# A gated cross-attention block with routed experts on eight cores: changes of order, 512-column expert products, and one softmax exponential as a power on GpSimd

## Chip, cores and metric

One Trainium2 chip, all eight NeuronCores, the same program on each with 4 of the 32 sequences. The metric is the device time of the slowest core in microseconds (us).

## What is computed

Input x is 32 sequences of 128 tokens by 128 features. With `LN` a layer norm:

```
x = x + tanh(g_xattn) * attention(LN(x), ctx, ctx, mask)   # 16 heads of width 8, biases on q, k, v and out
x = x + tanh(g_ffn)   * ffn(LN(x))
ffn(x):
  t = (x @ Wm + bm) in 8 slices of 16 features              # each token gives 8 rows of 16
  w = softmax(t @ expert_emb)                               # 16 experts, the best 2 are kept
  e = gelu(t @ W1[e] + b1[e]) @ W2[e] + b2[e]               # hidden width 64, all 16 experts are computed
  out = (sum of the kept experts, each by its w) @ Wo + bo
```

All is float32 at the interface; inside, some factors are split into bfloat16 parts.

## The kernel before, in words

A core holds its 4 sequences in two halves (g = 0, 1) of two sequences, 256 tokens each. Every engine has one instruction list written out by hand; an engine does its list strictly in order, and semaphores (`wait_ge`, `then_inc`) tie the lists together. "ACT" is ScalarE, "DVE" VectorE, "POOL" GpSimd, "PE" TensorE, "SP" the engine that issues the loads.

**Attention**, per sequence b. `peaks(b, i)` (PE, L892) computes scores of one quarter of the heads in bf16, `peak` (DVE, L413) reduces their maxima, `max_turn` (PE, L909) transposes them, `shift` (DVE, L421) makes the shift that is subtracted, `score_masks`, `scores`, `shifted` (PE, L917 to L951) build masked and shifted scores in four PSUM banks, `exps(b, h)` (ACT, L745) takes two exponentials of 128x1024, `values_sum` and `weights_sum` (PE, L962, L971) give numerator and denominator, `denominator` and `attended` (DVE, L460, L465) divide. The four score banks are single: masks of b+1 wait for `exps(b)`. Per half follow `attn_out` (PE, L974), `residual`, `ln2_bn`, `ln2_mean` (DVE, L470 to L484), `rstd` (POOL, L269: an add and a power of -0.5 on two columns), `ln2` (DVE, L486), `x2_turn`, `h_proj`, `logits` (PE, L984 to L1002), with ACT copying in between. `queries_apart(g)` (POOL, L289) makes four copies of the queries that `scores` reads, `quads_apart(g)` (DVE, L440) those that `peaks` reads.

**The weights W1** are prepared once: `w1_off` (ACT, L796), `w1_left` (POOL, L327), `w1_off` again (ACT, L800), `w1_stk` (POOL, L330). In ACT's list the two stand between `exps`: the first behind `exps(0)`, the second behind `exps(1)`, ahead of `exps(2)`. In POOL's list `w1_left` stands behind `residual_bias` (L314), which waits for `tbo` (DVE, L636).

**The gate** of half g, 128 x (16 rows x 16 experts) on all partitions: `peak_logit`, `logits_shift`, `gates_exp` (ACT, L815: Exp), `gate_sum`, `gate_inverse`, and beside it `best_ranks`, `top_rank`, `chosen`, `leave_out`, `second_ties`, `second_ranks` (mostly DVE, L491 to L544); then `gate_shares`, `share_parts`, `both` (POOL, L356 to L378), `gate_picked` (DVE, L547), `gates_turn` (PE, L1004), `gates_copy` (DVE, L556).

**The experts** are 32 units n, 16 for each half. Unit n is one slice f (16 features, 256 tokens) by one side s (8 experts): `first_product(n)` (PE, L1053) is 4 matmuls of 256 columns in bf16 into two PSUM banks, ACT takes one Gelu of 128x1024 (L840), `second_product(n)` (PE, L1073), issued two units later, is 4 matmuls of 256 columns in float32, each with a weight 32 columns wide. Two units fill one y bank (k = n // 2), which DVE adds a bias to and multiplies by the repeated gates: `biased` and `gated_held` for k = 0 to 9, `rep_copy` and `gated` after (L560 to L588). `repeat_gates(k)` (PE, L1018, 2 matmuls of 256 columns) stands behind the units that `REP_AT` (L59) names and waits for DVE's step k-2. Two pairs of PSUM banks take the first products in turn, so `first_product(n)` waits for Gelu n-2; `hid` has 5 buffers. In PE's list `behind(n)` (L1189) puts the second half's projections, `gates_turn` and `repeat_gates` between the products. In ACT's list `behind(n)` (L827) puts `h_split(1)` ahead of Gelu 7 and `gates_exp(1)` ahead of Gelu 11. Exp and Gelu stand in different activation tables, so each change between them is an `ACT_TABLE_LOAD`. The end is `sum_experts`, three projections, `finish` and the stores.

Of the kernel before, what the change touches and what calls it, by code (L numbers as in the profile page):

```python
# [16 lines left out]
ALU = mybir.AluOpType  # L17
# [60 lines left out]
def build(nc, x0, pack_a, pack_b, pack_c, pack_d, pack_e, mask_q, mask_k, w1, out):  # L78
    with ExitStack() as stack:
# [183 lines left out]
        def _(pool):  # L263
# [43 lines left out]
            for g in range(HALVES):  # L307
                queries_apart(g)
                values(g)
            pool.wait_ge(v_sb, HALVES)  # L310
            nc.gpsimd.memset(h_stk[H_STACK:P, :, :, :].rearrange("p g f n -> p (g f n)").bitcast(F32), 0.0).then_inc(h_zero, 1)
# [13 lines left out]

            pool.wait_ge(w1_off_ready, 1)
            nc.gpsimd.tensor_tensor(w1_left[:, :], w1_raw[:, :], w1_off[:, :], ALU.add).then_inc(w1_left_ready, 1)  # L327
            rstd(0, mv2, ve2, rs2, ln2_mv, ln2_ve, ln2_rs)
            pool.wait_ge(w1_off_ready, 2)
            nc.gpsimd.tensor_tensor(w1_stk[:, :], w1_left[:, :], w1_off[:, :], ALU.add).then_inc(w1_ready, 1)  # L330
# [54 lines left out]
            logits_shift(1)  # L385
            for g in range(HALVES):
# [11 lines left out]
        def _(dve):  # L398
# [215 lines left out]
            peak(0, 2)  # L614
            peak(0, 3)
# [113 lines left out]
        def _(act):  # L729
# [580 lines left out]
```

## Time and profile before

| | us |
|---|---|
| three runs | 114.14, 114.34, 115.39; median 114.34 |
| the profiled execution, its own time | 114.07 |
| span of its slowest core (core 0), first to last instruction | 112.3 |
| what lies around the span | 1.8 |
| busy: PE, DVE, ACT, POOL | 89.7, 68.5, 58.9, 46.2 |
| other cores' spans | 111.0 to 111.9 |

"Busy" is the time in which an engine worked; its share is an average over stages with different limits, so the stage has to be read. Times of rows are counted from the start of the span. Durations of neighbours on one engine overlap a little, because the next begins before the last one's end is written; where a pace matters, starts are subtracted.

### The profile page before, as it was taken

What the parts mean: (1) busy time and instruction counts of PE and PEld (TensorE: products, weight loads), DVE (VectorE), ACT (ScalarE), POOL (GpSimd) and SP (SyncE); (2) the same over time, 40 slices, a digit from 0 to 9 for tenths busy, and PEclk for the clock granted to TensorE, in tenths of its full rate; (3) what the DMA queues carried; (4) which work ended last, traced back from release to release, by engine and by line L of the source; (5) the groups of instructions that cost most, each with busy time, mean ns of one, the idle gap of its engine ahead of it and who ended that gap; (6) DMA issues with size and microseconds to landing.
All of it is one profiled execution on the core that took longest, in us unless ns stands there. A gap on an engine that the chain in (4) does not pass through costs nothing.

```text
span 112.3 us, 2676 instructions; the slowest of 8 cores (111.0 to 112.3 us)
## 1 busy us (share of the span) xinstructions
PE 89.7 (80%) x897; PEld 45.9 (41%) x897; DVE 68.5 (61%) x143; ACT 58.9 (52%) x76; POOL 46.2 (41%) x59
## 2 busy tenths in 40 slices
PE   4856988889969169707994989993999869999990
PEld 1315452224626004603873434551554334544570
DVE  0253868884382600495448959984798966795442
ACT  4122881081600460305249997799877727777610
POOL 6534999950006500390000356460048991340400
PEclk9997699999999966995579999999999999999999
DMA  1999910000000000000232001322000000000003
GB/s 14 210 292 315 297 47 3 0 10 4 0 0 6 3 0 0 6 3 0 88 91 66 0 6 53 89 65 82 0 0 0 6 0 0 0 6 0 0 6 93
DMA packets 4802, 5.22 MB, mean 46 GB/s; under 512 B 326, under 2 KB 4022, under 8 KB 4662
## 3 DMA queue, kind: packets, MB, share of 16 engines
q1 hardware_dynamic: 4646, 4.85, 15.0%
q10 hardware_dynamic: 144, 0.21, 0.7%
q8 instruction: 8, 0.13, 0.5%
q14 instruction: 4, 0.03, 0.1%
HBM read 3.98 MB, written 1.05 MB: 45 GB/s over the span
## 4 chain that ended last, share of the span: by engine, by line
PE 54%; issue 14%; DVE 12%; ACT 9%; POOL 3%; DMA 3%; DVEq 1%; ACTq 0%; POOLq 0%
PE psum L1086 13%; PE psum L1069 13%; PE psum L957 4%; PE psum L889 4%; DMA sb_a<-pack_a 3%; ACT hid L840 3%; PE psum L1034 3%; PE psum L938 3%; DVE q_quads L446 2%; DVE xn L409 2%; DVE m_sb L419 2%; POOL w_left L327 2%; ACT prob L751 2%; PE psum L876 2%; PE psum L993 2%
## 5 line engine op out<-in xcount | busy, mean ns | idle before, releaser
L840 ACT ACTIVATE hid<-psum 128x1024 f32<-128x1024 f32 x32 | 32.5, 1024 | 8.4 <-PE psum L1069 7.6
L1069 PE MATMUL psum<-h_stk,w_stk 128*128 128x256 bf16 x128 | 19.3, 275 | 2.5 <-ACT hid L840 2.5
L1086 PE MATMUL psum<-hid,sb_e 128*32 128x256 f32 x256 | 20.4, 390 | 0.0
L1069 PEld LDWEIGHTS psum<-h_stk,w_stk 128*128 128x128 bf16 x128 | 10.0, 97 | 15.6 <-issue 14.9
L751 ACT ACTIVATE prob<-psum 128x1024 f32<-128x1024 f32 x8 | 7.9, 1020 | 12.9 <-PE psum L948 12.9
L419 DVE TENSOR_REDUCE m_sb<-psum 128x4 f32<-128x512 f32 x16 | 10.6, 685 | 3.2 <-PE psum L906 3.2
L354 POOL TENSOR_TENSOR w_rep<-w_rep 128x512 f32<-128x512 f32 x7 | 9.1, 1318 | 8.4 <-DVE w_rep L587 6.1
L275 POOL TENSOR_SCALAR ve<-mv 128x2 f32<-128x2 f32 x4 | 0.9, 237 | 25.1 <-DVE mv L484 21.0
L889 PE MATMUL psum<-mask_kb,identb 128*128 128x512 bf16 x16 | 5.2, 434 | 3.7 <-ACT prob L751 3.6
L1086 PEld LDWEIGHTS psum<-hid,sb_e 128*32 128x32 f32 x256 | 5.2, 108 | 6.5 <-issue 5.8
L889 PE MATMUL psum<-mask_qb,identb 128*128 128x512 bf16 x16 | 6.3, 396 | 1.6 <-DVE m_sb L419 1.5
L293 POOL TENSOR_SCALAR q_diag<-q_full,sb_a 128x256 f32<-128x256 f32 x8 | 7.3, 929 | 0.1
L569 DVE TENSOR_TENSOR w_rep<-psum,prob 128x512 f32<-128x512 f32 x8 | 5.5, 687 | 2.9 <-PE psum L1034 2.9
L587 DVE SCALAR_TENSOR_TENSOR w_rep<-psum,sb_a,w_rep 128x512 f32<-128x512 f32 (+1 forms) x7 | 4.6, 672 | 3.3 <-PE psum L1086 3.2
L864 PE MATMUL psum<-sb_b,xn 128*128 128x128 f32 x8 | 1.8, 316 | 5.6 <-DVE xn L409 5.6
L906 PE MATMUL psum<-k_diag,q_quads 128*128 128x512 bf16 x16 | 6.2, 386 | 0.0
L1034 PE MATMUL psum<-gT,repb 128*128 128x256 bf16 x32 | 6.1, 273 | 0.0
L563 DVE TENSOR_SCALAR prob<-psum,sb_a 128x512 f32<-128x512 f32 x8 | 6.0, 745 | 0.1
L463 DVE RECIPROCAL rden<-psum 128x128 f32<-128x128 f32 x4 | 3.8, 951 | 2.6 <-PE psum L957 2.6
L938 PE MATMUL psum<-q_diag,k_full 32*128 32x512 f32 x32 | 5.3, 742 | 0.0
L957 PE MATMUL psum<-prob,v_blk 128*32 128x128 f32 x128 | 5.2, 312 | 0.0
L317 POOL TENSOR_TENSOR x<-x_sb,tbo 128x256 f32<-128x256 f32 x1 | 0.7, 737 | 10.4 <-DVE tbo L636 10.4
(134 smaller groups left out, 153.2 us busy)
## 6 DMA issues: line engine op xcount, KB each, us to landing
sb_e<-pack_e SPq DMA_DIRECT2D x1, 1032.0 KB, 11.0
w_raw<-w SPq DMA_DIRECT2D x1, 512.0 KB, 8.3
sb_d<-pack_d SPq DMA_DIRECT2D x1, 384.0 KB, 7.3
h_scr<-h_part SPq DMA_DIRECT2D x2, 192.0 KB, 2.0
h_stk<-h_scr SPq DMA_DIRECT2D x1, 384.0 KB, 3.6
h_stk<-h_scr SPq DMA_DIRECT2D x1, 288.0 KB, 3.8
mask_qi<-mask_q SPq DMA_DIRECT2D x1, 256.0 KB, 4.8
sb_c<-pack_c SPq DMA_DIRECT2D x1, 256.0 KB, 5.9
```

Of the source, the lines that this page charges most:

```text
L293: nc.gpsimd.tensor_scalar(q_diag[:, g * SEQ:(g + 1) * SEQ, j, :], q_full[:, g, :].rearrange("p (b n) -> p b n", n=S), col(C_HEAD + j), Non ...
L354: nc.gpsimd.tensor_tensor(z[:, g, 0, f, :], z[:, g, 0, f, :], z[:, g, 1, f, :], ALU.add).then_inc(z_sum, 1)
L419: nc.vector.reduce_max(m_sb[:, b, i, 0:IN_QUAD], peak_bank[k % 2].rearrange("p (j n) -> p j n", n=S), AXX).then_inc(m_ready, 1)
L751: nc.scalar.activation(prob[:, b % PROB_BUFS, 2 * h:2 * h + 2, :].rearrange("p i n -> p (i n)"), psum[:, 2 * h:2 * h + 2, :].rearrange("p ...
L840: nc.scalar.activation(hid[:, n % HID_BUFS, :], psum[:, slot:slot + 2, :].rearrange("p k n -> p (k n)"), ACT.Gelu).then_inc(hid_sb, 1)
L889: mm(dst[:, :], identb[:, :], mask_tile[:, b, :].unsqueeze(1).broadcast_to([P, IN_QUAD, S]), start=True, stop=False, skip_group_check=True)
L906: mm(peak_bank[k % 2], q_quads[:, g, i, first:first + S], k_diag[:, b, :, :].rearrange("p j n -> p (j n)"), start=False, stop=True, skip_g ...
L938: mm(score_bank[i], k_full[rows, g, first:first + S], q_diag[rows, b, :, :].rearrange("p j n -> p (j n)"), start=False, stop=False, skip_g ...
L957: last = mm(dst[c * 32:(c + 1) * 32, :], factor(c, j), prob[:, b % PROB_BUFS, c, j * S:(j + 1) * S], start=(j == 0), stop=(j == IN_QUAD - 1))
L1034: last = mm(rep_bank(k)[:, odd * N:(odd + 1) * N], repb[:, first:first + P], gT[:, g, pair, :], start=True, stop=True)
L1069: last = mm(bank[2 * (n % 2) + k // 2][:, k % 2 * N:(k % 2 + 1) * N], w1_stk[:, tile * P:(tile + 1) * P], h_stk[:, g, f, :], start=True, s ...
L1086: last = mm(y_bank[k % 2][t * 32:(t + 1) * 32, n % 2 * N:(n % 2 + 1) * N], at["w2"][:, tile * 32:(tile + 1) * 32], hid[:, n % HID_BUFS, t ...
```

## The change

It makes these edits; all else stays.

1. **W1 earlier.** ACT does both `w1_off` directly behind `v_copy(1)`, ahead of `exps(0, 0)`. POOL does `queries_apart(0)`, `values(0)`, `w1_left`, `values(1)`, `w1_stk`, `queries_apart(1)`; the rest of its list moves up behind these. `tbo`, `tbf` and `pickb` (DVE) are done among the early `peak`s.
2. **Attention order.** PE and DVE lists of the later sequences change as shown: `shifted(b)` directly behind `scores(b)` or one `peaks`, `denominator(0)` behind `shift(2)`, `ln2(0)` behind `attended(2)`, `residual(1)` with its statistics ahead of `peak_logit(0, 1)`. `attn_out(1)` writes another PSUM region (`out_psum`) and stands ahead of the units.
3. **Second half's projections earlier**: `x2_turn(1)` behind unit 2 (was 6), `h_proj(1)` behind 4 (was 6), `logits(1)` behind 6 (was 8), `h_split(1)` ahead of Gelu 5 (was 7).
4. **512-column units**: a unit is now half a side of a pair of slices. `first_product` is 2 matmuls of 512 columns; `second_product(k)` is 4 matmuls of 512 columns for two units at once, issued behind unit 2k+3.
5. **The power**: `gates_exp(1)` on ACT goes; POOL computes e to the power of `lg_sh` (128x256) behind `logits_shift(1)`.

```diff
-            for g in range(HALVES):
-                queries_apart(g)
-                values(g)
+            queries_apart(0)
+            values(0)
+            pool.wait_ge(w1_off_ready, 1)
+            nc.gpsimd.tensor_tensor(w1_left[:, :], w1_raw[:, :], w1_off[:, :], ALU.add).then_inc(w1_left_ready, 1)
+            values(1)
+            pool.wait_ge(w1_off_ready, 2)
+            nc.gpsimd.tensor_tensor(w1_stk[:, :], w1_left[:, :], w1_off[:, :], ALU.add).then_inc(w1_ready, 1)
+            queries_apart(1)
...
+            def gates_power(g):
+                t = gates[g]
+                pool.wait_ge(shift_ready, g + 1)
+                powers = [P, SEQ * FH * EXPERTS]
+                nc.gpsimd.tensor_tensor(t["ex"][:, :, :].rearrange("p a e -> p (a e)"), col(C_E).broadcast_to(powers),
+                                        t["lg_sh"][:, :, :].rearrange("p a e -> p (a e)"), ALU.pow).then_inc(ex_ready, 1)
...
             logits_shift(1)
+            gates_power(1)
...
             peak(3, 0)
+            peak(3, 1)
+            shift(2)
             denominator(0)
             attended(0)
-            shift(2)
-            peak(3, 1)
...
             ln2_mean(0)
-            ln2(0)
             denominator(2)
             attended(2)
+            ln2(0)
+            denominator(3)
+            attended(3)
             h_parts(0)
             low(0, h_part, h_left, h_mid, h_low)
+            residual(1)
+            ln2_bn(1)
+            ln2_mean(1)
             peak_logit(0, 1)
             logits_shift(0)
             best_ranks(0)
             top_rank(0, 1)
-            residual(1)
+            ln2(1)
             chosen(0, 1)
...
             v_copy(1)
+            act.wait_ge(w1_in, 16)
+            nc.scalar.activation(w1_off[:, :], w1_raw[:, :], ACT.Copy, scale=col(C_W1A)).then_inc(w1_off_ready, 1)
+            act.wait_ge(w1_left_ready, 1)
+            nc.scalar.activation(w1_off[:, :], w1_left[:, :], ACT.Copy, scale=col(C_W1B)).then_inc(w1_off_ready, 1)
             exps(0, 0)
...
             exps(3, 0)
+            exps(3, 1)
             act.wait_ge(x2T_ps, 1)
             nc.scalar.copy(x2T[:, 0, :], turn_bank[:, 0:N]).then_inc(x2T_sb, 1)
-            exps(3, 1)
...
-                if n == 7:
+                if n == 5:
                     h_split(1, turn_bank)
-                if n == 11:
-                    gates_exp(1)
...
             def first_product(n):
-                for k in range(SIDE_TILES):
+                for k in range(2):
+                    tile = s * SIDE_TILES + 2 * (n % 2) + k
+                    last = mm(bank[2 * (n % 2) + k], w1_stk[:, tile * P:(tile + 1) * P], h_stk[:, g, pair, :].rearrange("p f n -> p (f n)"),
...
             def second_product(k):
+                pe.wait_ge(hid_sb, 2 * k + 2)
                 for t in range(SIDE_TILES):
+                    tile, slot = s * SIDE_TILES + t, (2 * k + t // 2) % HID_BUFS
+                    last = mm(y_bank[k % 2][t * 32:(t + 1) * 32, :], at["w2"][:, tile * 32:(tile + 1) * 32],
+                              hid[:, slot, t % 2 * 2 * N:(t % 2 + 1) * 2 * N], start=True, stop=True)
...
             scores(1)
             peaks(3, 0)
+            shifted(1)
+            peaks(3, 1)
             values_sum(0)
-            shifted(1)
+            max_turn(2)
             weights_sum(0)
...
-            if n >= Y_LAG:
-                second_product(n - Y_LAG)
+            if n > Y_LAG and n % 2 == 1:
+                second_product((n - Y_LAG) // 2)
```

## Rows read from the trace of the kernel before

**Rows 1.** The page's slices: granted clock of PE, 40 equal slices of 2.8 us
```profile
PEclk9997699999999966995579999999999999999999
```
**Rows 2.** Busy time by stage: start:end, length, engines' busy us (instructions), clock, DMA share, GB/s
```profile
17.00:36.90 19.90, 17.93 (x204) 7.70 (x202) 12.71 (x23) 5.19 (x6) 9.22 (x12) 1.00 0.01 3
36.90:60.40 23.50, 15.00 (x172) 8.98 (x172) 10.99 (x22) 8.70 (x13) 4.74 (x5) 0.78 0.11 30
60.40:78.40 18.00, 14.86 (x154) 7.32 (x154) 14.18 (x33) 16.01 (x18) 7.43 (x12) 1.00 0.16 46
91.50:106.70 15.20, 15.20 (x181) 7.58 (x184) 10.23 (x15) 10.57 (x11) 5.24 (x5) 1.00 0.00 1
106.70:112.30 5.60, 2.83 (x32) 2.12 (x24) 1.97 (x5) 0.42 (x2) 0.00 (x0) 0.98 0.17 50
```
**Rows 3.** ACT in order of time, attention: start, length, instruction, idle before it
```profile
38.14 1.15 ACT L800 ACTIVATE w_off<-w_left,sb_a 128x1024 bf16<-128x1024 f32 x1 [7.26 <-POOL w_left L327]
39.19 1.92 ACT L751 ACTIVATE prob<-psum 128x1024 f32<-128x1024 f32 x2
```
**Rows 4.** PE in order of time, attention
```profile
30.77 1.03 PE L889 MATMUL psum<-mask_kb,identb 128*128 128x512 bf16 x4
40.34 1.93 PE L889 MATMUL psum<-mask_kb,identb 128*128 128x512 bf16 x4 [3.32 <-ACT prob L751]
50.59 0.63 PE L864 MATMUL psum<-sb_b,xn 128*128 128x128 f32 x2 [3.63 <-DVE xn L409]
53.06 1.94 PE L957 MATMUL psum<-prob,v_blk 128*32 128x128 f32 x32
57.37 1.10 PE L957 MATMUL psum<-prob,sb_d 128*32 128x128 f32 x32
```
**Rows 5.** POOL and DVE in order of time, where they meet
```profile
47.58 2.12 POOL L330 TENSOR_TENSOR w_stk<-w_left,w_off 128x1024 bf16<-128x1024 f32 x1
47.72 2.61 DVE L409 TENSOR_SCALAR xn<-x,mv,rs 128x128 f32<-128x128 f32 x2 [1.43 <-POOL rs L277]
64.11 0.60 DVE L409 TENSOR_SCALAR xn<-x,mv,rs 128x128 f32<-128x128 f32 x2
73.28 1.42 POOL L317 TENSOR_TENSOR x<-x,tbf 128x256 f32<-128x256 f32 x2
74.22 0.76 DVE L506 SCALAR_TENSOR_TENSOR tie<-lg_sh,sb_e 128x256 f32<-128x256 f32 x1
```
**Rows 6.** ACT in order of time, from the first Gelu to Gelu 13
```profile
60.39 7.39 ACT L840 ACTIVATE hid<-psum 128x1024 f32<-128x1024 f32 x7
74.26 1.28 ACT L817 ACT_TABLE_LOAD   x1
75.55 0.42 ACT L817 ACTIVATE ex<-lg_sh 128x256 f32<-128x256 f32 x1
75.99 1.28 ACT L840 ACT_TABLE_LOAD   x1
77.28 2.94 ACT L840 ACTIVATE hid<-psum 128x1024 f32<-128x1024 f32 x3
```
**Rows 7.** PE in order of time, one unit with repeated gates, and the last units
```profile
81.10 0.61 PE L1069 MATMUL psum<-h_stk,w_stk 128*128 128x256 bf16 x4
81.54 0.38 PE L1034 MATMUL psum<-gT,repb 128*128 128x256 bf16 x2
81.86 0.64 PE L1086 MATMUL psum<-hid,sb_e 128*32 128x256 f32 x8
82.43 0.61 PE L1069 MATMUL psum<-h_stk,w_stk 128*128 128x256 bf16 x4
105.21 0.61 PE L1086 MATMUL psum<-hid,sb_e 128*32 128x256 f32 x8
105.64 0.61 PE L1104 MATMUL psum<-w_rep,sb_e 128*32 128x256 f32 x8
```
**Rows 8.** DVE in order of time, the second half's gate
```profile
79.44 0.69 DVE L569 TENSOR_TENSOR w_rep<-psum,prob 128x512 f32<-128x512 f32 x1 [2.29 <-PE psum L1034]
85.84 0.75 DVE L563 TENSOR_SCALAR prob<-psum,sb_a 128x512 f32<-128x512 f32 x1
93.03 0.69 DVE L569 TENSOR_TENSOR w_rep<-psum,v_blk 128x512 f32<-128x512 f32 x1
```
**Rows 9.** One line's instructions on POOL: min/median/max ns; first and last start
```profile
L277 POOL TENSOR_TENSOR rs<-ve,sb_a x4: 713/720/723, 6.2 to 63.2; 128x2 f32<-128x2 f32 x4
L275 POOL TENSOR_SCALAR ve<-mv x4: 222/228/268, 5.8 to 62.8; 128x2 f32<-128x2 f32 x4
```

More of the change, by code:

```diff
@@ L324, in _ @@
                 residual_bias(g, x2[:, g, :], x_of[g], tbo, xn_ready, xb_ready)
[L326 to L330, printed above, removed]
             pool.wait_ge(e_in, 16)
             nc.gpsimd.tensor_copy(repb[:, :], at["rep"]).then_inc(repb_ready, 1)
+            rstd(0, mv2, ve2, rs2, ln2_mv, ln2_ve, ln2_rs)
             ranks = at["rank"].unsqueeze(1).broadcast_to(TK)
@@ L472, in residual @@
                 dve.wait_ge(xb_ready, g + 1)
-                nc.vector.scalar_tensor_tensor(out=x2[:, g, :], in0=turn_bank[:, 0:N], scalar=tgx[:, 0:1], in1=x2[:, g, :],
+                nc.vector.scalar_tensor_tensor(out=x2[:, g, :], in0=out_psum(g), scalar=tgx[:, 0:1], in1=x2[:, g, :],
                                                op0=ALU.mult, op1=ALU.add).then_inc(x2_ready, 1)
@@ L977, in attn_out @@
                     pe.wait_ge(shifts_ready, SEQS)
-                else:
-                    pe.wait_ge(lg_sb, g)
                 for b in range(SEQ):
-                    last = mm(turn_bank[:, b * D:(b + 1) * D], attnT[:, g, b * S:(b + 1) * S], at["wo"], start=True, stop=True)
+                    last = mm(out_psum(g)[:, b * D:(b + 1) * D], attnT[:, g, b * S:(b + 1) * S], at["wo"], start=True, stop=True)
                 last.then_inc(wo_ps, 1)
@@ L986, in x2_turn @@
                 pe.wait_ge(x2_ready, g + 1)
+                if g == 1:
+                    pe.wait_ge(lg_sb, 1)
                 halves_turn(g, x2n, turn_bank, x2T_ps)
@@ L1050, in unit @@
                 g, r = n // UNITS, n % UNITS
-                return g, 2 * (r // 4) + r % 2, r // 2 % 2
+                return g, slice(2 * (r // 4), 2 * (r // 4) + 2), r // 2 % 2
             def first_product(n):
-                g, f, s = unit(n)
+                g, pair, s = unit(n)
                 if n == 0:
@@ L1066, in first_product, with second_product @@
                     pe.wait_ge(h_stk_in[g], 16)
-                for k in range(SIDE_TILES):
-                    tile = s * SIDE_TILES + k
-                    last = mm(bank[2 * (n % 2) + k // 2][:, k % 2 * N:(k % 2 + 1) * N], w1_stk[:, tile * P:(tile + 1) * P], h_stk[:, g, f, :],
+                for k in range(2):
+                    tile = s * SIDE_TILES + 2 * (n % 2) + k
+                    last = mm(bank[2 * (n % 2) + k], w1_stk[:, tile * P:(tile + 1) * P], h_stk[:, g, pair, :].rearrange("p f n -> p (f n)"),
                               start=True, stop=True)
                 last.then_inc(pre_ps, 1)
-            def second_product(n):
-                g, f, s = unit(n)
-                k = n // 2
-                pe.wait_ge(hid_sb, n + 1)
+            def second_product(k):
+                s = k % 2
+                pe.wait_ge(hid_sb, 2 * k + 2)
                 if k == 0:
@@ L1171, in _ @@
             scores(2)
+            shifted(2)
             values_sum(1)
-            shifted(2)
+            max_turn(3)
             weights_sum(1)
-            max_turn(3)
             score_masks(3)
             scores(3)
+            shifted(3)
             attn_out(0)
-            shifted(3)
             values_sum(2)
             weights_sum(2)
+            values_sum(3)
             x2_turn(0)
+            weights_sum(3)
             h_proj(0)
-            values_sum(3)
             logits(0)
             first_stacks()
-            weights_sum(3)
+            attn_out(1)
             def behind(n):
-                if n == 1:
-                    attn_out(1)
+                if n == 2:
+                    x2_turn(1)
+                if n == 4:
+                    h_proj(1)
                 if n == 6:
-                    x2_turn(1)
-                    h_proj(1)
-                if n == 8:
                     logits(1)
```

39 lines of the change are left out of this document (14 added, 25 removed).

## The prediction, made before the result was known

> **What bounds the kernel now.** I read the granted clock over the span first [rows 1], then busy time by stage [rows 2], then PE and ACT in order of time through the attention, then the same around the unit loop. Three stretches have different limits.
>
> From 36.9 to 60.4 nothing is busy: PE works 15.0 of 23.5 us at a mean clock of 0.78 [rows 2]. Two waits make it. PE stands 3.32 us ahead of the masks of the last sequence, for exponentials which start only at 39.19 because ACT's list has the second w_off in front of them, at 38.14, after 7.26 us of waiting for POOL [rows 3, 4]. PE stands 3.63 us again at 50.59 for xn, whose two short instructions took 2.61 us beside POOL's 2.12 us w_stk, and 0.60 us at 64.11 [rows 4, 5]. After both waits PE runs at the lower of its two levels, 1.2 GHz: slices at 0.6 and 0.5 [rows 1], four masks in 1.93 us against 1.03, one values_sum in 1.94 against 1.10 for its sister at full clock [rows 4].
>
> From 60.4 to 78.4 ACT binds, 16.0 of 18.0 us [rows 2], of which a round trip to Exp and back: 74.26 to 77.28, that is 3.0 us [rows 6].
>
> From 78.4 PE binds, 15.20 of 15.20 us in the later part [rows 2]. A unit with repeated gates lasts 1.33 us (81.10 to 82.43 [rows 7]): first product 0.44, gates 0.32 and second product 0.57 from start to start. A Gelu with its gap takes 1.06 (7.39 / 7 [rows 6]). After the last second product, 5.6 us of tail [rows 2].
>
> **The change, part by part.** The sum is made against the profiled execution (span 112.3, time 114.07, which is 0.3 under the median of the runs).
>
> *W1 earlier.* Gone: the 3.3 us wait, since exps(2) then stands behind nothing but scores(2); and w_stk away from xn: 2.61 - 0.60 = 2.0 us. With the waits goes the low clock: masks 0.9, the scores behind them 0.8 and attn_out 0.2; and between 50.6 and 57.4 values_sum 0.8 and h_proj, logits and first_stacks, which I put together at 1.9 (about half of their time). That is 1.9 + 2.7. Sum of gains 3.3 + 2.0 + 1.9 + 2.7 = 9.9. I bound the clock terms from 0 (another wait keeps the clock low) to 4.6.
> Paid: ACT's two w_off (1.15 each) fit ahead of the first exponential, for which ACT waits idle. POOL's w_left now runs from about 18.5 to 20.7, just on quads_apart(1), which reads and writes SBUF like xn: I expect it to end 0.95 us later, and the first scores with it (bounds 0, if it isn't held, and 2.1, the whole w_left). queries_apart(1) ends about 27.8, ahead of scores(2) at about 33. SP's only dependent, the row of ones that waits for the cleared h_stk, has 20 us of slack.
>
> *Attention order.* values_sum(3) now waits for attended(2), since they share a bank, while DVE has put denominator(2) ahead of ln2(0): 0.85 us given back. DVE does residual(1) and its statistics (0.5 + 0.5 + 0.35 and semaphore gaps, 1.9 in all) ahead of peak_logit(0); the Exp of half 0 waits for that, and the Gelu table behind it: 1.9 us given back at this point, though the second half gains from it. Bounds of the two: 0 to 2.8.
> First Gelu: 60.4 - 9.9 + 0.95 + 0.85 + 1.9 = 54.2 us, 6.2 earlier.
>
> *To Gelu 12.* Before, Gelu 0 to Gelu 12 is 60.4 to 78.2, 17.8 us [rows 6]. The table trip goes, -3.0 us. But first products 0 and 1 are now done by 51.1 and PE waits to 55.3 for Gelu 0: 4.2 us, longer than the two waits after which the clock was low. So units 2 to 4 run at 1.2 GHz with x2_turn and the first second product among them; at twice their length they run past Gelu's pace by about 1.3 us. h_split(1) is moved, not added. PE's own pace is now 0.86 (4 matmuls of 512 columns, which start some 0.215 apart, the spacing of the four masks at full clock [rows 4]) + 0.97 for the pair's second product (0.43 from start to start at 256 columns without a change of kind [rows 7], twice that, and one change at 0.11) = 1.83 us a pair, under Gelu's 2.13: no wait. Net gain -3.0 + 1.3 and, from the earlier place of the projections, -0.8: 2.5 us. Gelu 12 starts at about 69.5.
>
> *From Gelu 12 on.* PE's pair with repeated gates costs 1.83 + 0.44 = 2.27 against 2.66: -0.39 for each of 10 pairs, if PE still bound. It does not at first: DVE does. By hand the second half's logits reach DVE's best_ranks(1) at 68.5, when POOL has begun the power at 67.85. best_ranks has two SBUF inputs; beside POOL it took 0.76 us instead of 0.41 and ended after POOL's instruction [rows 5]. xn was held for all of w_stk. So I take it that best_ranks(1) waits until the power is over, at E = 67.85 + X. Behind it in DVE's list stand top_rank, biased(4), gated_held(0), for which repeat_gates(2) waits, and so units 14 and on. From E the list runs without a hole: 2.5 us to gated_held(1), then what lasted from 79.44 to 86.6 before (7.15 us [rows 8]), then 4.15 to biased(9) (5.65 before, less the 1.45 that a wait took), gated_held(8) at 1.0 more, with 0.6 for gate_picked beside POOL, and from there PE's pace, 12.3 us to the end of the last second product against 13.66 before (93.03 to 106.69 [rows 2, 8]): E + 27.7.
>
> *The power.* Its X has no row of its shape. Two columns of a power took 0.72 us, of an add 0.23 [rows 9]; an add of 256 columns 0.71 (1.42 / 2 [rows 5]). If the extra 0.49 is fixed, X is 1.2 (and hardly under 0.72). If it goes by column, X is 0.49 / 2 x 256 = 63 us. In ratio, 3.1 x 0.71 = 2.2 us. I take 2.2, the value nearest to the rows that take 256 columns, and keep both ends. E = 70.05, the last second product ends at 97.75 against 106.69: 8.9 earlier, of which 6.2 and 2.5 came before Gelu 12. PE's shorter products are worth only 0.2 here, as DVE is late.
>
> Time: 114.07 - 8.9 = 105.1 us. In X it is 102.9 + X.
>
> The Trainium skill (GPSIMD Engine Reference, Specifications) says that GpSimd's way to SBUF is shared with VectorE, to the cost of DVE instructions in a two-port mode or with two SBUF inputs. That speaks against this change, and the trace agrees in both cases (2.61 against 0.60 us, 0.76 against 0.41 [rows 5]). If it did not hold for a power, E would be 68.5 and the time about 103.6. The skill (ScalarE: Activation LUTs, What ACT_TABLE_LOAD costs) counts about 1.28 us for a load and 1.38 for a drain. Here the load is 1.28 and the next instruction starts 0.01 to 0.02 us behind it [rows 6]; by the page the trip would be 5.7 us and 2.7 more would be gained ahead of Gelu 12, by the trace not.
>
> **The rivals.**
> - *The power goes by column, and POOL becomes the bound.* DVE's two-input instructions, then gate_sum(1), wait for it, and PE behind repeat_gates. From X = 11.1 us the time is 114, from 12.3 over 1% slower; at 63 us it is about 166. For it: 0.49 us extra for two columns is all that the trace has. Against: a software routine may well have that as a start-up. Chance 0.14.
> - *The power is of middle size*, X from 4 to 12: 107 to 114 us. It is partly hidden in what was an idle hole of POOL, if DVE is not held: then up to X = 5 nothing is lost. Chance 0.17 (0.13 of it faster by over 1%).
> - *The attention gives back more*: the clock stays low in spite of shorter waits, quads_apart is held for all of w_left, or the 4.2 us wait costs more than 1.3. Up to 4.6 of the 9.9 us don't come: 107 to 111. For it: rows 1 show low clock after each wait over 3 us. Against: in the new order I find no wait over 1.7 us ahead of the units. Chance 0.09.
> - *DVE is not held and PE stays at full clock in the first units*: 1.5 + 1.3 less, and some of the 0.39 a pair shows: 101 to 103.5. Chance 0.10.
>
> **How the numbers follow.** The forecast (X up to 4) has 0.50, with its own range 103.5 to 107.5, and 105.1 is its sum. The range for 8 in 10 goes from 101.5 (DVE not held, clock high) to 112.0 (X about 9, or the attention gives back half): it leaves out 0.14 for the first rival and some 0.05 at the edges. Over 1% faster (below 113.2, about what a measurement of this kernel can tell from no change): 0.50 + 0.13 + 0.09 + 0.10 = 0.82; within 1%: 0.04; slower by over 1%: 0.14.
>
> **What would show it.** Right: exps(2) follows without w_off ahead of it, and masks(3) near 36.8 at full clock; xn near 0.6 us; first Gelu near 54; no table load after it; a hole of some 4 us in PE ahead of unit 2, then low clock; best_ranks(1) ending just behind the power; second products of 0.85 to 1.0 us a pair. Wrong: a power much over 4 us, with PE waiting for DVE from unit 14 on; a first Gelu after 57; or DVE running on beside the power.

## The result, and the profile after: 26.9% slower, and more than all of it is one instruction

| | before | after |
|---|---|---|
| median of 4 runs, us | 114.24 (113.54 to 115.39) | 144.68 (144.12 to 145.10) |
| ratio, 95% interval | | 1.2687 (1.2602 to 1.2773) |
| profiled execution, own time / span | 114.07 / 112.3 | 144.99 / 143.0 (core 0; other cores 139.6 to 142.7) |
| busy: PE, DVE, ACT, POOL | 89.7, 68.5, 58.9, 46.2 | 84.3, 70.2, 54.5, 87.6 |

In some executions of any version the cores of one die show a lower granted clock and take longer; ratios leave these executions out, medians count them, and where it matters the others are called undisturbed.

The forecast was 105.1 us. What came is the rival that had 0.14: the power goes by column, and GpSimd becomes the bound. The page of the profile after says it in four lines: busy time, share of the span and instructions; 40 slices of 3.6 us; and the chain that ended last.

```profile
PE 84.3 (59%) x698; PEld 36.3 (25%) x705; DVE 70.2 (49%) x143; ACT 54.5 (38%) x73; POOL 87.6 (61%) x60
...
PE   5666949979995451999993000000000595799992
...
PEclk9999995999999997579999655555555569999999
...
POOL ex L352 29%; PE psum L1099 9%; PE psum L1082 7%; PE psum L970 6%; DMA sb_c<-pack_c 4%; PE psum L902 3%; PE psum L1047 2%; DVE m_sb L434 2%; PE psum L951 1%; DVE q_quads L461 1%; PE psum L919 1%; DVE parts L569 1%; PE psum L1116 1%; PE psum L1006 1%; DVE pickb L646 1%
```

TensorE has nine empty slices, and one instruction of GpSimd is 29% of the chain. Busy time by stage (start:end, length, then busy us and instructions of PE, weight loads, DVE, ACT and POOL, then clock, DMA share, GB/s), the first two stages from the times of [rows 2], the second ending at the first Gelu, then cut where the power begins and ends and behind the last second product:

```profile
17.00:36.90 19.90, 16.38 (x167) 6.93 (x173) 15.06 (x21) 5.82 (x6) 13.37 (x14) 0.91 0.01 4
36.90:55.60 18.70, 11.62 (x201) 7.75 (x202) 10.97 (x29) 6.96 (x12) 2.09 (x4) 1.00 0.13 38
55.60:69.90 14.30, 13.09 (x71) 4.51 (x76) 8.53 (x20) 11.24 (x13) 5.08 (x9) 0.76 0.10 29
69.90:111.00 41.10, 6.29 (x42) 1.92 (x42) 4.49 (x9) 6.12 (x7) 41.10 (x1) 0.62 0.03 10
111.00:137.40 26.40, 22.39 (x152) 7.55 (x158) 19.22 (x31) 14.97 (x16) 14.63 (x17) 0.88 0.00 1
```

The attention did get shorter: from 36.9 to the first Gelu it takes 18.7 us at full clock, against 23.5 at 0.78 in [rows 2]. But the first stage fell to 0.91, and the first units, full in [rows 2], to 0.76. Then the power. Its place on POOL, in order of time, with `w_left` at its new one:

```profile
17.39 2.13 POOL L314 TENSOR_TENSOR w_left<-w_raw,w_off 128x1024 f32<-128x1024 f32 x1
...
69.12 0.62 POOL L345 TENSOR_TENSOR lg_sh<-lg,best 128x256 f32<-128x256 f32 x1 [1.14 <-DVE best L510]
69.89 41.14 POOL L352 TENSOR_TENSOR ex<-sb_a,lg_sh 128x256 f32<-128x256 f32 x1
```

and what DVE did beside it:

```profile
17.44 3.34 DVE L461 COPY q_quads<-q_bf 32x256 bf16<-32x256 bf16 x4
...
70.19 0.59 DVE L521 SCALAR_TENSOR_TENSOR tie<-lg_sh,sb_e 128x256 f32<-128x256 f32 x1
...
73.75 0.74 DVE L578 TENSOR_SCALAR prob<-psum,sb_a 128x512 f32<-128x512 f32 x1
111.13 0.42 DVE L555 TENSOR_REDUCE gden<-ex 128x16 f32<-128x256 f32 x1 [36.64 <-POOL ex L352]
...
120.47 1.41 DVE L569 TENSOR_TENSOR parts<-parts,picked 128x768 bf16<-128x768 bf16 x1
```

One subtraction of 128x256 takes 0.62 us and the power behind it 41.14. DVE is not held by it: `best_ranks(1)` (L521) starts 0.3 us into the power and takes 0.59 (0.41 with nothing beside it), the rest runs at its normal length until 74.5. Then `gate_sum(1)` (L555) really needs the result and stands 36.64 us; everything behind it in DVE's list stands too. ACT (first exponentials of sequence 2, first Gelu, Gelu 12) and PE in order of time:

```profile
36.11 1.94 ACT L766 ACTIVATE prob<-psum 128x1024 f32<-128x1024 f32 x2 [5.63 <-PE psum L961]
...
55.59 1.94 ACT L853 ACTIVATE hid<-psum 128x1024 f32<-128x1024 f32 x2
...
71.59 1.94 ACT L853 ACTIVATE hid<-psum 128x1024 f32<-128x1024 f32 x2 [0.47 <-PE psum L1082]
```

```profile
21.65 0.59 PE L902 MATMUL psum<-mask_qb,identb 128*128 128x512 bf16 x1 [2.17 <-DVE m_sb L434]
...
37.81 1.04 PE L902 MATMUL psum<-mask_kb,identb 128*128 128x512 bf16 x4
...
56.76 1.01 PE L1082 MATMUL psum<-h_stk,w_stk 128*128 128x512 bf16 x2 [3.94 <-ACT hid L853]
...
58.98 1.94 PE L1099 MATMUL psum<-hid,sb_e 128*32 128x512 f32 x8
...
112.62 0.59 PE L1047 MATMUL psum<-gT,repb 128*128 128x256 bf16 x2 [36.38 <-DVE w_rep L584]
...
122.23 0.61 PE L1028 MATMUL psum<-identb,parts 128*128 128x128 bf16 x8 [2.12 <-DVE parts L569]
122.77 1.07 PE L1099 MATMUL psum<-hid,sb_e 128*32 128x512 f32 x8
...
125.17 1.06 PE L1099 MATMUL psum<-hid,sb_e 128*32 128x512 f32 x8
...
127.58 1.06 PE L1099 MATMUL psum<-hid,sb_e 128*32 128x512 f32 x8
```

Behind three waits of PE (2.17, 3.94, 36.38 us) its work runs at 1.2 GHz: behind the first a mask takes 0.59 us instead of 0.38, behind the other two a second product 1.94 us instead of 1.06. Behind a fourth, of 2.12 us at 122.23, it does not (1.07). `masks(3)`, 1.93 us in [rows 4], takes 1.04 at full clock.

### The profile page after: what moved, and what is told of

It reads as the page before. It is cut to its first block, busy times and chain, and to the rows that moved or that the text cites. A ratio compares the mean times of both kernels' runs of the same rounds, so it can differ in the third digit from the quotient of the medians.

```text
span 143.0 us, 2267 instructions; the slowest of 8 cores (139.6 to 143.0 us)
## 1 busy us (share of the span) xinstructions
PE 84.3 (59%) x698; PEld 36.3 (25%) x705; DVE 70.2 (49%) x143; ACT 54.5 (38%) x73; POOL 87.6 (61%) x60
## 4 chain that ended last, share of the span: by engine, by line
PE 38%; POOL 30%; DVE 13%; issue 8%; DMA 4%; ACT 2%; SPq 1%; DVEq 1%; POOLq 0%; ACTq 0%
POOL ex L352 29%; PE psum L1099 9%; PE psum L1082 7%; PE psum L970 6%; DMA sb_c<-pack_c 4%; PE psum L902 3%; PE psum L1047 2%; DVE m_sb L434 2%; PE psum L951 1%; DVE q_quads L461 1%; PE psum L919 1%; DVE parts L569 1%; PE psum L1116 1%; PE psum L1006 1%; DVE pickb L646 1%
## 5 line engine op out<-in xcount | busy, mean ns | idle before, releaser
L853 ACT ACTIVATE hid<-psum 128x1024 f32<-128x1024 f32 x32 | 31.4, 1022 | 48.5 <-PE psum L1082 48.5
L352 POOL TENSOR_TENSOR ex<-sb_a,lg_sh 128x256 f32<-128x256 f32 x1 | 41.1, 41138 | 0.1
L1082 PE MATMUL psum<-h_stk,w_stk 128*128 128x512 bf16 x59 | 19.8, 422 | 4.9 <-ACT hid L853 3.9
L555 DVE TENSOR_REDUCE gden<-ex 128x16 f32<-128x256 f32 x2 | 0.8, 414 | 36.6 <-POOL ex L352 36.6
L1099 PE MATMUL psum<-hid,sb_e 128*32 128x512 f32 x128 | 18.8, 661 | 0.1
L1047 PEld LDWEIGHTS psum<-gT,repb 128*128 128x128 bf16 x32 | 3.1, 100 | 40.7 <-issue 37.3
L1082 PEld LDWEIGHTS psum<-h_stk,w_stk 128*128 128x128 bf16 x64 | 5.1, 103 | 20.5 <-issue 19.8
L374 POOL TENSOR_TENSOR share<-ex,grcp 128x256 f32<-128x256 f32 x2 | 1.2, 620 | 7.8 <-DVE grcp L559 7.8
L970 PE MATMUL psum<-prob,v_blk 128*32 128x128 f32 x128 | 4.3, 275 | 1.7 <-DVE attnT L483 1.7
L590 DVE COPY w_rep<-psum 128x512 f32<-128x512 f32 x6 | 4.1, 684 | 1.2 <-PE psum L1047 1.2
```

What stands on the lines that cost most here:

```text
L352: nc.gpsimd.tensor_tensor(t["ex"][:, :, :].rearrange("p a e -> p (a e)"), col(C_E).broadcast_to(powers), t["lg_sh"][:, :, :].rearrange("p ...
L853: nc.scalar.activation(hid[:, n % HID_BUFS, :], psum[:, slot:slot + 2, :].rearrange("p k n -> p (k n)"), ACT.Gelu).then_inc(hid_sb, 1)
L970: last = mm(dst[c * 32:(c + 1) * 32, :], factor(c, j), prob[:, b % PROB_BUFS, c, j * S:(j + 1) * S], start=(j == 0), stop=(j == IN_QUAD - 1))
L1047: last = mm(rep_bank(k)[:, odd * N:(odd + 1) * N], repb[:, first:first + P], gT[:, g, pair, :], start=True, stop=True)
L1082: last = mm(bank[2 * (n % 2) + k], w1_stk[:, tile * P:(tile + 1) * P], h_stk[:, g, pair, :].rearrange("p f n -> p (f n)"), start=True, sto ...
L1099: last = mm(y_bank[k % 2][t * 32:(t + 1) * 32, :], at["w2"][:, tile * 32:(tile + 1) * 32], hid[:, slot, t % 2 * 2 * N:(t % 2 + 1) * 2 * N] ...
```

## The experiments

My theory after reading this: one term, X, is wrong, and the rest of the sum stands. The rivals: the change of order loses time too, hidden behind the power; the power's price hangs on its numbers or on its neighbours.

**1. The change without the power** (Exp on ACT ahead of Gelu 11, as before).

```diff
-            gates_power(1)
...
+                if n == 11:
+                    gates_exp(1)
```

> The changed kernel with the second half's exponential back on ScalarE, ahead of Gelu 11; all other edits stay. Theory (the power alone is the loss): the 36.6 us for which gate_sum waited go, and with them about 1.5 us of low clock behind it; ScalarE's table trip costs 3.0 us at Gelu 11, of which some 1 to 2 reach the end. From the changed kernel's profile: gate_sum at 74.4 + 31.9 to the end - 1.5 + 2 = 106.8 us of span, some 108.5 us, ratio to before about 0.95. Rival (the power hides a second loss in the order or in the 512-column products): 113 us or more.

Measured: 110.31 us (4 runs, 109.67 to 118.73) against 114.35, ratio 0.9622 (0.9556 to 0.9687). So the rest of the change is a gain, and removing the one instruction from the change is worth 34 us. But it is 1.8 us over my figure. The trace has the first Gelu at 54.39 and the table trip at 68.05, and PE shows what the trip costs besides itself:

```profile
72.23 0.84 PE L1083 MATMUL psum<-h_stk,w_stk 128*128 128x512 bf16 x2 [2.75 <-ACT hid L854]
...
73.43 1.94 PE L1100 MATMUL psum<-hid,sb_e 128*32 128x512 f32 x8
...
86.04 0.99 PE L1029 MATMUL psum<-identb,parts 128*128 128x128 bf16 x8 [2.24 <-DVE parts L568]
86.96 1.94 PE L1100 MATMUL psum<-hid,sb_e 128*32 128x512 f32 x8
```

Twice PE waits over 2 us, for the Gelu behind the trip and for `gate_picked(1)`, and twice the second product behind the wait is at the low clock. That is core 0, the slowest, whose span is 108.3 us. Core 1 of the same execution has the same wait and keeps its clock:

```profile
72.54 0.59 PE L1083 MATMUL psum<-h_stk,w_stk 128*128 128x512 bf16 x2 [2.75 <-ACT hid L854]
...
73.28 1.06 PE L1100 MATMUL psum<-hid,sb_e 128*32 128x512 f32 x8
```

All eight cores wait 2.75 us there. On the three whose second product then takes 1.06 us, `gate_picked(1)` takes 0.56 us, PE's second wait is 1.27 to 1.28, and the spans are 104.5 to 105.0. On core 0 `gate_picked(1)` takes 1.53. So the 1.8 us over my figure go with the clock behind these waits; what decides the clock these runs do not show.

**2. The kernel before with the power alone.**

```diff
+            gates_power(1)
...
-                if n == 11:
-                    gates_exp(1)
```

> The kernel before with only the second half's exponential moved to GpSimd as a power. Theory (a price of 41.1 us, and the first wait is gate_sum): the power runs from 73.3 to 114.4, gate_sum was at 81.0 before and would be at 78 without the table trip, so PE waits some 36 us; 114 + 33.4 + 1.5 of low clock = 149 us, no table load behind Gelu 10. Rival (the price belongs to its surroundings in the changed kernel): the power is shorter than 35 us here.

Measured: 149.86 us (one run), 114.35 before: +35.5. On DVE the wait for the power, which takes 41.14 us again on POOL:

```profile
115.03 0.42 DVE L549 TENSOR_REDUCE gden<-ex 128x16 f32<-128x256 f32 x1 [35.53 <-POOL ex L346]
```

The same length with other neighbours. The two results together account for the change: the edits without the power give -4.0, the power alone +35.5, in sum 145.8, and 144.7 was measured.

**3. Half of the power.** The power on 128 columns; the exponential of the other 128 is left out and their shifted logits copied.

```diff
+                nc.gpsimd.tensor_copy(t["ex"][:, half:, :], t["lg_sh"][:, half:, :])
+                nc.gpsimd.tensor_tensor(t["ex"][:, 0:half, :]..., col(C_E).broadcast_to(powers), t["lg_sh"][:, 0:half, :]..., ALU.pow)
```

> The changed kernel with the power on half of the columns (128 of 256); the other half is only copied, so the exponential of those rows is left out. Theory (price by column on a fixed start): two columns take 0.72 us and 256 take 41.14, a line through both is 0.40 + 0.159 for each column, so 128 columns take 20.8 us, plus a copy of 0.4 us ahead; the time falls by 20.4 us to about 124. Rival (a large fixed part, such as code loaded at the first wide use, or a price set by the values): over 25 us, or under 17.

Measured: 126.36 us (one run).

```profile
70.19 20.74 POOL L354 TENSOR_TENSOR ex<-sb_a,lg_sh 128x128 f32<-128x128 f32 x1
```

The 128 columns take 20.74 us. From there to 256 it is 20.40 us more, 0.159 us a column. The line through 256 columns and the 0.72 us for two of [rows 9] is 0.40 + 0.159 for each column, and gives 20.8 for 128. `gate_sum(1)`'s wait fell to 16.45 us and the time by 18.3 of the 20.4: what the shorter power saves comes through almost whole.

**4. Does the price hang on the numbers?** The change with the power's second operand a constant column, -0.5, in place of `lg_sh`: the exponential is left out, the wait for `lg_sh` stays.

```diff
-                                        t["lg_sh"][:, :, :].rearrange("p a e -> p (a e)"), ALU.pow).then_inc(ex_ready, 1)
+                                        col(C_HALF).broadcast_to(powers), ALU.pow).then_inc(ex_ready, 1)
```

> The kernel after with the second operand of the 256-column power a constant column (-0.5) in place of lg_sh: the exponential is left out, the wait for lg_sh stays. If the price goes by the column, whatever the numbers (0.40 + 0.159 us for each): 41.1 us and about 144 us in all. If it goes by the values (large negative exponents dearer than -0.5): well under 41 us. I expect 41.1 us, since two columns at an exponent of -0.5 fit the same line.

Measured: 144.52 us (one run).

```profile
68.06 41.14 POOL L352 TENSOR_TENSOR ex<-sb_a 128x256 f32<-128x256 f32 x1
```

41.14 us again, to the last digit. The price goes by the column, for these two sets of exponents alike.

**5. An exponential without a table load and without a power.** The shifted logit x is at most 0, and e^x = (1+t)/(1-t) with t = tanh(x/2).

```diff
+                nc.gpsimd.tensor_scalar(flat("share"), flat("ex"), -1.0, 1.0, ALU.mult, ALU.add).then_inc(th_den, 1)
+                nc.gpsimd.tensor_scalar(flat("share_left"), flat("ex"), 1.0, None, ALU.add).then_inc(th_den, 1)
...
+                nc.gpsimd.tensor_tensor(flat("ex"), flat("share_left"), flat("share"), ALU.mult).then_inc(ex_ready, 1)
...
+                nc.vector.reciprocal(flat("share"), flat("share")).then_inc(th_inv, 1)
...
+                nc.scalar.activation(gates[g]["ex"][:, :, :], gates[g]["lg_sh"][:, :, :], ACT.Tanh, scale=0.5).then_inc(th_ready, 1)
```

> The changed kernel with the second half's exponential as (1 + t) / (1 - t), t = tanh(x / 2): Tanh on ScalarE ahead of Gelu 11, two adds on GpSimd, a reciprocal of 256 columns on VectorE, a product on GpSimd. If Tanh needs no table load beside Gelu, ScalarE pays 0.4 us in place of 3.0, VectorE 1.9 us more (0.95 us for 128 columns), on an engine that binds there. Theory (VectorE binds from unit 12): 108 us, within 1% of the first kernel of this call. Rival (ScalarE's trip is what the end follows): 2 us less than that one, 106. If Tanh loads a table: 2 us more.

Measured: 109.02 us (5 runs, 108.02 to 109.34), ratio 0.9498 (0.9400 to 0.9595). ACT between two Gelus, and DVE's part:

```profile
68.73 0.41 ACT L852 ACTIVATE ex<-lg_sh 128x256 f32<-128x256 f32 x1
69.03 1.02 ACT L875 ACTIVATE hid<-psum 128x1024 f32<-128x1024 f32 x1
```

```profile
72.33 1.75 DVE L570 RECIPROCAL share<-share 128x256 f32<-128x256 f32 x1
```

Tanh starts when the Gelu ahead of it ends, and the next Gelu 0.3 us later, with no table load. That is the aim of the change, ACT freed of the 3.0 us trip, for 1.75 us of DVE. Of the 3.0, the medians show 1.3, between the 0.5 of my theory and the 2 of its rival, and the two intervals overlap. PE now waits 1.6 us for DVE's gated step on every core: on three cores the second product behind it is at full clock and the spans are 103.1 to 103.5, on the other five it takes 1.79 to 1.94 us and they are 106.1 to 106.8.

The Trainium skill (ScalarE: Activation LUTs, Table sets: the hidden batching unit) has the rule to batch functions by their set, since tables are loaded by set and not by function. The trace agrees in that Exp costs two loads here and Tanh none.

**6. 512 columns or 256?** Experiment 1 with the units of the kernel before, and the kernel before with the units of the change.

```diff
-                for k in range(2):
-                    last = mm(bank[2 * (n % 2) + k], ..., h_stk[:, g, pair, :].rearrange("p f n -> p (f n)"),
+                for k in range(SIDE_TILES):
+                    last = mm(bank[2 * (n % 2) + k // 2][:, k % 2 * N:(k % 2 + 1) * N], ..., h_stk[:, g, f, :],
```

> The kernel with the exponential back on ScalarE (110.3 us), now with the units of before: 4 matmuls of 256 columns each. Theory (VectorE binds between units 12 and 22, TensorE only behind them): the 512-column products are worth 0.39 us a pair on the last 5 pairs, 2 us: 112.3. Rival (TensorE binds all along): 0.26 to 0.39 us on each of 16 pairs, 5 us: 115.

Measured: 112.25 us (4 runs), before 115.06, ratio 0.9769 (0.9675 to 0.9863): 1.9 us over experiment 1, by medians; the two intervals just touch. In the profiled execution the two cores with full clock behind the trip have spans of 106.7 and 107.4, where experiment 1 has 104.5 to 105.0.

> The kernel before with the 512-column units alone. Theory: TensorE bound at 1.33 us a unit from unit 12 on, so 0.39 us a pair on 10 pairs would be 3.9 us, of which VectorE's own work lets some 2 to 3 through: 111.5 us. Rival (VectorE takes it all): 114. Rival (more, as first units gain too): under 110.

Measured: 115.57 us (4 runs, 115.32 to 120.34, one of them undisturbed at 115.35) against 115.06: no gain, and 4 us over my figure. PE's rows tell why:

```profile
77.50 0.69 PE L1069 MATMUL psum<-h_stk,w_stk 128*128 128x512 bf16 x2 [2.75 <-ACT hid L840]
...
78.55 1.94 PE L1086 MATMUL psum<-hid,sb_e 128*32 128x512 f32 x8
```

PE waits at the two places of experiment 1, here 2.75 and 2.10 us, where the kernel before has 1.93 and 1.45, and the second product behind each wait takes 1.94 us. Again the cores of one execution differ. In this table they are sorted by the second product behind the two waits (full: 1.06 or 1.07 us; low: 1.49 to 1.94), with their spans in us and, in brackets, how many they are:

| profiled execution | full behind both | low behind the first alone | low behind both |
|---|---|---|---|
| kernel before, 512 columns (this one) | 108.4 (1) | 109.7 to 110.8 (3) | 112.2 to 113.5 (4) |
| experiment 1 | 104.5 to 105.0 (3) | 105.2 to 107.6 (3) | 107.9, 108.3 (2) |
| W1 early, 512 columns (experiment 9) | 102.3 (1) | 104.0 to 105.3 (4) | 107.8 to 108.1 (3) |

The kernel before has full clock behind both waits on all cores, at 111.0 to 112.3. W1 early with 256 columns has 105.6 to 107.4. So the wide units pay some 3 us on the one core of each that keeps its clock, and nothing or less on those whose clock falls twice; the slowest core sets the time. `gate_picked(1)` goes with it: 1.39 to 1.57 us on all cores of the last column, 0.55 to 1.00 on the others.

**7. The hold on `quads_apart(1)`.** Experiment 1 with `w_left` kept back until DVE's four copies are done.

```diff
+            pool.wait_ge(quads_ready[1], QUADS)
             nc.gpsimd.tensor_tensor(w1_left[:, :], w1_raw[:, :], w1_off[:, :], ALU.add).then_inc(w1_left_ready, 1)
```

> The kernel with the exponential back on ScalarE (110.3 us), where GpSimd's w1_left also waits for VectorE's quads_apart(1), which took 2.5 to 3.3 us beside it. Theory (the long GpSimd instruction holds the four copies, and the attention follows them): the copies take about 1.0 us, the first exponential and all behind it come 1.5 to 2 us earlier: 108.5 us. Rival (the copies have slack, or something else sets the first exponential): within 0.5 us of 110.3.

Measured: 111.67 us (5 runs, 108.86 to 111.99). The two undisturbed runs, 108.86 and 109.36, both lie under the three of experiment 1 (109.67 to 110.56), so some 1 us may be gained of the 2 that I expected; two runs do not settle it. The trace shows how little room there is: in experiment 1 the copies took 2.53 us and ACT did its second `w_off` at 19.61, well ahead of its first exponentials at 22.68. Here, DVE and ACT:

```profile
18.39 0.96 DVE L461 COPY q_quads<-q_bf 32x256 bf16<-32x256 bf16 x4
...
23.25 1.95 DVE L644 TENSOR_SCALAR tbf<-sb_e,tgf 128x128 f32<-128x128 f32 x1
```

```profile
21.71 1.15 ACT L811 ACTIVATE w_off<-w_left,sb_a 128x1024 bf16<-128x1024 f32 x1 [4.32 <-POOL w_left L315]
22.76 1.92 ACT L766 ACTIVATE prob<-psum 128x1024 f32<-128x1024 f32 x2
```

The copies are free, 0.96 us, but the exponentials start no earlier (22.76), for now the second `w_off` is in front of them; and `w_stk`, two us later, holds `tbf` (1.95 us, 0.36 in experiment 1). So a hold on DVE is traded for one on ACT.

**8. W1 early alone**, all else as before (`tbo` moves with it, `tbf` and `pickb` stay).

```diff
+            queries_apart(0)
+            values(0)
+            pool.wait_ge(w1_off_ready, 1)
+            nc.gpsimd.tensor_tensor(w1_left[:, :], w1_raw[:, :], w1_off[:, :], ALU.add).then_inc(w1_left_ready, 1)
+            values(1)
...
-            exps(0, 0)
...
+            act.wait_ge(w1_in, 16)
```

> The kernel before with the early preparation of W1 (and of tbo) alone, exponential on ScalarE and 256 columns as before. Theory: the waits of 3.3 and 2.0 us and 3 to 4.6 us of low clock go, 1.6 are paid at quads_apart(1): the first Gelu comes about 7 us earlier, the end 6 to 7: 107.5 us, which would be better than with all other edits of order. Rival (order edits are needed for it): 110 or more.

Measured: 109.13 us (4 runs, 108.85 to 109.60) against 115.06, ratio 0.9502 (0.9438 to 0.9565). That is 1.6 over my figure, and yet the first edit alone is under experiment 1, which holds all edits but the power (0.9622; the two intervals just touch). First Gelu on ACT:

```profile
55.54 7.39 ACT L842 ACTIVATE hid<-psum 128x1024 f32<-128x1024 f32 x7
```

On the slowest cores it comes 1.1 us later than in experiment 1, over the eight cores it does not (53.3 to 55.5 here, 53.3 to 56.3 there). Seven Gelus follow without a gap, and PE has no wait over 1 us ahead of unit 2, where experiment 1 has one of 3.51.

**9. Combinations on top of it.** W1 early with the tanh ratio; with 512-column units; with both.

```diff
-                    gates_exp(1)
+                    gates_tanh(1)
```

> The kernel before with two things alone: W1 early, as in the run that had only that (109.1 us against 114.4), and in the second half the exponential as (1+t)/(1-t) with t = tanh(x/2), Tanh on ACT with no table load (0.41 us), two adds and a product on GpSimd, a reciprocal of 1.75 us on DVE, in place of Exp with its two table loads (3.0 us). Theory A (ACT's table trip sets the pace of the units there): 109.1 - 2.6 = 106.5 us. Theory B (DVE is as close a bound, and pays 1.75 us more and 1.0 less in gate_sum's wait): 108.3 us. I expect B, 108.3 us.

```diff
-                for k in range(SIDE_TILES):
+                for k in range(2):
+                    tile = s * SIDE_TILES + 2 * (n % 2) + k
```

> The kernel before with W1 early and 512-column units, the rest of the order as before, exponential on ACT. Put on the kernel before alone, the units gave nothing (115.57 against 115.06), since gates_turn(1) stopped TensorE for 4.4 us. In the change's order they gave 112.25 - 110.31 = 1.9 us. Theory A (the wait for the second half's gates takes all that the wider units give, wherever the units start): 109.1 us. Theory B (the units give the same 1.9 us once W1 is early): 107.2 us. I expect A, 109.0 us, with a wait of TensorE of over 3 us ahead of gates_turn(1).

```diff
+                    gates_tanh(1)
...
+                for k in range(2):
```

> W1 early, tanh ratio and 512-column units together, the rest of the order as before. If the second half's gates bound both of the runs beside it, the shorter way of ACT helps the gates only where DVE isn't the bound: 108 us. If instead the three gains add (5.2 + 2.6 + 1.9): 104.6 us. I expect 107.5 us.

| beside 114.08 us before | us (runs) | ratio, 95% |
|---|---|---|
| W1 early, tanh | 108.23 (5) | 0.9436 (0.9356 to 0.9516) |
| W1 early, 512 columns | 110.36 (6) | 0.9685 (0.9616 to 0.9754) |
| W1 early, tanh, 512 columns | 106.29 (4) | 0.9312 (0.9256 to 0.9369) |

The last is the best version of the study, 6.9% under the kernel before and 1.2 us under my figure; the first came as expected. I expected 109.0 for the second: it was 110.36, slower than W1 early alone (intervals apart), so there the wide units cost 1 to 2 us. With tanh they gain 1.9 by medians, with intervals that just touch. The wait that I named, at `gates_turn(1)`, was 2.10 us and not over 3. W1 early alone has PE waits of 1.93 (behind the table trip) and 1.44 us (at `gates_turn(1)`), both with full clock behind them; with 512 columns, PE:

```profile
72.02 0.68 PE L1071 MATMUL psum<-h_stk,w_stk 128*128 128x512 bf16 x2 [2.75 <-ACT hid L842]
...
73.05 1.94 PE L1088 MATMUL psum<-hid,sb_e 128*32 128x512 f32 x8
...
85.68 0.71 PE L1017 MATMUL psum<-identb,parts 128*128 128x128 bf16 x8 [2.10 <-DVE parts L556]
86.32 1.94 PE L1088 MATMUL psum<-hid,sb_e 128*32 128x512 f32 x8
```

Both waits are longer by 0.7 to 0.8 us, and both second products behind them cost 0.9 more. That is the slowest core; the first wait is 2.75 us on all eight, the second 1.26 to 2.28, and the table of experiment 6 has what the clock makes of it. With tanh, the wait for ACT is gone. In its place PE waits 1.60 us at 74.14 for DVE, which has the 1.74 us reciprocal ahead of `gated_held`, and is at the low clock behind it (row below). So is one other core, and these two have the longest spans, 104.5 and 104.2; the six with full clock behind the same wait have 102.0 to 103.9.

The best one differs from experiment 5 (0.9498) in the edits 2 and 3, the attention's order and the earlier projections, and in the place of `tbf` and `pickb`. Its PE behind the wait, and its ACT:

```profile
74.14 0.38 PE L1065 MATMUL psum<-gT,repb 128*128 128x256 bf16 x2 [1.60 <-DVE w_rep L595]
...
75.69 1.94 PE L1117 MATMUL psum<-hid,sb_e 128*32 128x512 f32 x8
```

```profile
50.85 0.41 ACT L844 ACTIVATE ex<-lg_sh 128x256 f32<-128x256 f32 x1
...
53.14 3.80 ACT L871 ACTIVATE hid<-psum 128x1024 f32<-128x1024 f32 x4
...
66.33 0.41 ACT L848 ACTIVATE ex<-lg_sh 128x256 f32<-128x256 f32 x1
```

and the same place of experiment 5 on PE:

```profile
55.53 1.01 PE L1104 MATMUL psum<-h_stk,w_stk 128*128 128x512 bf16 x2 [3.94 <-ACT hid L875]
```

Half 0's Exp is at 50.85 against 52.64, so the first Gelu is 1.2 us earlier (53.14 against 54.36); there is no 3.94 us hole and no low clock behind it, so Tanh is 2.4 us earlier (66.33 against 68.73); the spans differ by 2.3 (104.5 and 106.8). These are the slowest cores. By the medians of all eight the first Gelu is 0.4 us earlier (53.4 against 53.8) and Tanh 1.0 (66.9 against 68.0), and a part of the rest is that five cores have the low clock behind the 1.6 us wait there and two here. The edits 2 and 3 together do not pay here. My reading is that they bring PE's first products forward, which only makes a hole, and put half 1's layer norm ahead of half 0's gate; neither was run by itself.

## Why the prediction was wrong, point by point

- **The step that failed** is the size of X. The sum "102.9 + X" would have given 144.0 for the measured 41.14, against 144.99 for that execution. I took 2.2, "the value nearest to the rows that take 256 columns", a ratio of 3.1 to an add. The row of an add was not near in what mattered: it shared the width, but not the operation. The row of the same operation (0.72 for two columns against 0.23 [rows 9]) left fixed and per-column cost open, and I treated the per-column reading as the far end. It was the right one in kind; its size, 63, was 1.5 times too large, since 0.40 of the 0.72 us is fixed (experiments 3 and 4). With the ends at 1.2 and 63 us and nothing between them but a choice, 0.14 for the dear end was too little.
- **The formula was right partly by luck.** E came at 111.03, 2.0 us later than 67.85 + 41.14, as the power began at 69.89. From E to the last second product it took 26.4 us and not 27.7. And the hold that I built E on did not exist.
- **"best_ranks(1) waits until the power is over" was wrong.** It took 0.59 us at 70.19. What waited was `gate_sum(1)`, by data. The Trainium skill (GPSIMD Engine Reference, Specifications) has GpSimd's way to SBUF shared with VectorE, with contention for DVE instructions in a two-port mode or with two SBUF inputs. The trace shows DVE stretched beside adds of 1024 columns (copies of 3.34 us against 0.96, `tbf` 1.95 against 0.36). Beside this power it hardly does: of three two-input instructions one took 0.59 (0.41 in experiment 2) and two 0.41.
- **W1 early**: the mechanism was right, the 3.3 us wait is gone, `masks(3)` at full clock (37.81, I had 36.8). Alone it is worth 5% of the time, 5.7 us. The hold of `quads_apart(1)` I had at 0.95 us against the kernel before, with an upper bound of 2.1. There the copies stood beside another GpSimd instruction and took 1.56 (row below). The 3.34 here is 1.8 more, the 2.53 of experiment 1 is 1.0 more. Here it made a 2.17 us wait of PE and low clock to 25 us. "No wait over 1.7 us ahead of the units" missed that.

```profile
19.33 1.56 DVE L446 COPY q_quads<-q_bf 32x256 bf16<-32x256 bf16 x4
```

- **First Gelu** 54.2: 55.59 in this execution, 54.36 to 54.39 in the two without the power. For the 1.9 us that the second layer norm costs half 0's gate, Exp is 1.8 later than in the best version on the slowest cores, but 0.8 by the medians of all eight: the term was rather too large.
- **The hole ahead of unit 2** was right: 3.94 us for 4.2, units 2 to 4 at 1.2 GHz (58.98). Gelu 12 came at 71.59 for 69.5: 1.4 of the 2.1 from the first Gelu.
- **512 columns**: I gave them 0.2 us. PE's pair at pace is 2.40 us (125.17 to 127.58), not 2.27, for 2.66 before. What they give in the time is from 1 to 2 us lost to 1.9 us gained, and on a core that keeps its clock some 2 to 3 us gained (experiments 1, 6 and 9).
- **The counterfactual.** With X near 2.2 I had 105.1. The version nearest to that, ACT without a trip and a little more on DVE, took 109.0, outside the forecast's own range of 103.5 to 107.5. So 3 to 4 of the 9 us of promised gain were wrong apart from X, of which the reciprocal may be a part. The forecast's 105.1 is a span of 103.3, and the three cores of experiment 5 that keep their clock have 103.1 to 103.5: most of the missing part goes with the low clock behind a 1.6 us wait that the sum did not have. And 2.7 us come back where the edits 2 and 3 are undone (109.0 to 106.3). These two were measured beside different runs of the kernel before; their ratios are 0.9498 (0.9400 to 0.9595) and 0.9312 (0.9256 to 0.9369).
- **A slip in the second rival.** By 102.9 + X, X from 4 to 12 gives 107 to 115, not 114. Nothing hangs on it.

Not settled: what decides whether the clock falls behind a wait. Beside the table of experiment 6, two 1.80 us waits at the same place of PE's list, in the profiles of the 256-column version of experiment 6 and of W1 early alone, had full clock behind one and low behind the other.

## What to carry to other kernels

An operation that has a row only at a tiny size has no price at a large one. If two readings of that row lie fifty times apart, the change must be forecast from both, or the operation priced by itself at two sizes before it is put on a path. And before a faster order is given to an engine, ask whom it then waits for: TensorE's early start cost a hole of 3.9 us and the clock behind it, and one edit of the change, W1 early, was at least as good alone as with all the others but the power. And look at all cores of a profile: the slowest one can be slow by its clock alone, which need not come from the edit under study. To free ScalarE from a table trip, look first for the same function through one that runs beside the resident one.

## What the hardware showed that I had not expected

- A power on GpSimd costs 0.40 us and 0.159 us for each column of 128 partitions: 0.72 (2), 20.74 (128), 41.14 (256), whichever of two sets of exponents; an add or subtraction of 256 columns costs 0.62 to 0.73.
- This long instruction hardly slowed DVE in the 4.6 us in which DVE worked beside it (one of its instructions 0.59 us for 0.41), while GpSimd's 2.13 us add of 1024 columns stretched four copies of DVE on 32 partitions from 0.96 to 3.34 us.
- Tanh ran between Gelus with no table load, 0.41 us for 128x256, where Exp paid two loads of 1.28.
- The length of PE's wait alone did not tell its clock. In one execution of experiment 1, all cores waited 2.75 us, and the second product behind it took 1.06 us on three and 1.81 to 1.94 on five. Over the versions it was low behind waits of 1.60 (the best version, 74.14), 2.10, 2.17 and 2.24 us, full behind 1.93 (W1 early alone, 73.60), 2.12 (the change, 122.23) and 2.30 (the best version, 83.75).
